# Attention scores and value products as four 64 by 64 tiles of TensorE

### Which function is being tuned?

```python
k_new = concat([keys @ Wk.T + bk, key_grid @ Wgk.T + bgk])   # per head: 64 x 333
v_new = concat([values @ Wv.T + bv, key_grid @ Wgv.T + bgv]) # per head: 333 x 64
att = einsum('bhqd,bhdk->bhqk', q, k_new) * scale
att = softmax(where(mask, -inf, att[..., :nk]) ++ att[..., nk:])
out = einsum('bhqk,bhkd->bhqd', att, v_new)
return out @ Wo.T + bo
```

### What was edited?

The scores of a tile become two matmuls, one for each 64 queries, and both heads together use the four quarters of the array. The product with the values is cut in two halves of 64 keys of each block of 128. One half is summed in `proj`, the other in the bank of the odd transposes, `prt[1]`. ScalarE copies the second sum to SBUF (`copy_output`), VectorE adds the first (`output_sum`), and the rounding and the remainder read the added result. Both come later in their engine's order: the rounding after the fourth exponential, the remainder after the weighing of the fourth score tile. The second transpose of a pair waits for the copy. The third block of keys is now always multiplied with all its 128 rows, so the unused rows of `v_s` are cleared once.

```diff
-                        pe.matmul(score[m][:, 0:NK], q_s[half(i), j % RING, t * P:t * P + P],
-                                  k_s[half(i), j % RING, :], start=True, stop=True).then_inc(score_full, 1)
+                    stand(pe, pe_stood)
+                    for c in range(2):
+                        for i in range(2):
+                            mm = pe.matmul(score[2 * t + i][half(c), 0:NK],
+                                           q_s[half(i), j % RING, t * P + c * DK:t * P + c * DK + DK],
+                                           k_s[half(i), j % RING, :], start=True, stop=True)
+                            if c == 1:
+                                mm.then_inc(score_full, 1)
...
             def queries(b, j):
-                wait(pe, o_ready, PAIRS * b + j - 1)
+                wait(pe, o_summed, PAIRS * b + j - 1)
...
+                if m == 1:
+                    wait(pe, o_copied, PAIRS * p + j)
...
+                stand(pe, pe_stood)
                 for k in range(3):
-                    rows = KT_TILES[k]
                     for i in range(2):
                         h = 2 * j + i
-                        mm = pe.matmul(proj[half(i), S:2 * S], v_s[0:rows, k, h * DK:h * DK + DK],
-                                       prob_t[0:rows, i, k, :], start=(k == 0), stop=(k == 2))
+                        for r, ps in enumerate((proj[:, S:2 * S], prt[1][:, 0:S])):
+                            mm = pe.matmul(ps[half(i), :], v_s[half(r), k, h * DK:h * DK + DK],
+                                           prob_t[half(r), i, k, :], start=(k == 0), stop=(k == 2))
                 mm.then_inc(out_full, 1)
...
+            def copy_output(b, j):
+                act.wait_ge(out_full, PAIRS * b + j + 1)
+                wait(act, o_summed, PAIRS * b + j)
+                act.activation(o_part[:, :], prt[1][:, 0:S], ACT.Copy).then_inc(o_copied, 1)
+
             def round_output(b, j):
-                act.wait_ge(out_full, PAIRS * b + j + 1)
-                act.activation(o_t[0][:, :], proj[:, S:2 * S], ACT.Copy).then_inc(o_rounded, 1)
+                act.wait_ge(o_summed, PAIRS * b + j + 1)
+                act.activation(o_t[0][:, :], o_sum[:, :], ACT.Copy).then_inc(o_rounded, 1)
...
+            def output_sum(b, j):
+
+                dve.wait_ge(o_copied, PAIRS * b + j + 1)
+                wait(dve, o_ready, PAIRS * b + j)
+                dve.tensor_tensor(o_sum[:, :], proj[:, S:2 * S], o_part[:, :], ALU.add).then_inc(o_summed, 1)
+
             def output_rest(b, j):
                 dve.wait_ge(o_rounded, PAIRS * b + j + 1)
-                dve.tensor_tensor(o_t[1][:, :], proj[:, S:2 * S], plain(o_t[0][:, :]), ALU.subtract
+                dve.tensor_tensor(o_t[1][:, :], o_sum[:, :], plain(o_t[0][:, :]), ALU.subtract
                                   ).then_inc(o_ready, 1)
...
                     if j == 0 and route:
-                        output_rest(p - 1, PAIRS - 1)
+                        output_sum(p - 1, PAIRS - 1)
                     if j > 0 and attend:
-                        output_rest(p, j - 1)
+                        output_sum(p, j - 1)
...
                         invert(p, j, 3)
                         weigh(p, j, 3)
+                    if j == 0 and route:
+                        output_rest(p - 1, PAIRS - 1)
+                    if j > 0 and attend:
+                        output_rest(p, j - 1)
...
+            pool.memset(v_s[:, 2, :], 0.0)
```

More of the change, by code:

```diff
@@ L436, in attention_and_router @@
         prob_t = sb("prob_t", [P, 2, 3, S])
+        o_part = sb("o_part", [P, S])
+        o_sum = sb("o_sum", [P, S])
         o_t = split("o_t", [P, S])
@@ L499, in attention_and_router @@
         prt_full, prob_t_ready = sem("prt_full"), sem("prob_t_ready")
-        out_full, o_rounded, o_ready = sem("out_full"), sem("o_rounded"), sem("o_ready")
+        out_full, o_copied, o_summed = sem("out_full"), sem("o_copied"), sem("o_summed")
+        o_rounded, o_ready = sem("o_rounded"), sem("o_ready")
         o_proj_full, o_proj_free = sem("o_proj_full"), sem("o_proj_free")
@@ L512, in attention_and_router @@
         dve_stood, pool_stood, sp_stood = sem("dve_stood"), sem("pool_stood"), sem("sp_stood")
+        pe_stood = sem("pe_stood")
         block = ctx.enter_context(nc.Block())
@@ L946, in period @@
                     if j == 0 and route:
+                        copy_output(p - 1, PAIRS - 1)
+                    if j > 0 and attend:
+                        copy_output(p, j - 1)
+                    if attend:
+                        exponential(p, j, 3)
+                    if j == 0 and route:
                         round_output(p - 1, PAIRS - 1)
@@ L949, in period @@
                         round_output(p, j - 1)
-                    if attend:
-                        exponential(p, j, 3)
                     others(p, j)
```

### What does the profiler show before the change?

The page is one execution under the profiler, slowest core; times in us unless marked ns, Lnnn a source line. Parts: engine busy times, 40 slices in busy tenths (PEclk is TensorE's granted clock), DMA queues, the critical chain, the costliest instruction groups (busy, mean ns, idle before and its releaser), DMA issues. The chain is left out here.

```text
span 2592.2 us, 64759 instructions
## 1 busy us (share of the span) xinstructions
PE 2499.6 (96%) x17680; PEld 2002.0 (77%) x17680; DVE 1675.4 (65%) x6261; ACT 1655.3 (64%) x4560; POOL 1468.1 (57%) x1446
## 2 busy tenths in 40 slices
PE   7979999999999999999999999999999999994998
PEld 6857777877777777777777777777777778773997
DVE  3335676666666666766666666676666766663775
ACT  3327666666666666666666666666666666663664
POOL 1125666666666666666666666666666666662122
PEclk9989999999999999999999999999999999996999
DMA  7661111111111111111111111111111111102341
GB/s 257 218 193 39 51 50 43 44 40 46 50 48 46 44 47 45 48 45 41 46 45 44 43 42 44 44 43 40 40 32 43 44 42 43 39 25 94 123 171 70
DMA packets 119967, 165.41 MB, mean 64 GB/s; under 512 B 55574, under 2 KB 69910, under 8 KB 117742
## 3 DMA queue, kind: packets, MB, share of 16 engines
q1 hardware_dynamic: 106350, 142.77, 18.5%
q0 software_dynamic: 6656, 11.93, 1.2%
q10 hardware_dynamic: 6912, 10.10, 1.1%
HBM read 115.83 MB, written 58.03 MB: 67 GB/s over the span
## 5 line engine op out<-in xcount | busy, mean ns | idle before, releaser
L1262 POOL TENSOR_SCALAR prob<-prob,inv_total 128x333 f32<-128x333 f32 x512 | 598.0, 1176 | 609.3 <-DVE inv_total L1009 609.3
L1003 DVE CUSTOM_DVE_ANT_0 masked<-score,mask_add 128x333 f32<-128x333 f32 x1024 | 475.7, 502 | 578.9 <-PE score L702 560.8
L887 ACT ACTIVATE prob<-masked,low 128x333 f32<-128x333 f32 x1024 | 575.9, 564 | 251.9 <-DVE low L1003 251.9
L894 ACT ACTIVATE prob_t<-prt 128x384 f32<-128x384 f32 x1024 | 474.6, 492 | 101.4 <-PE prt L726 98.9
L726 PE MATMUL prt<-consts,prob 128*128 128x128 f32 x3072 | 466.4, 274 | 6.8 <-POOL prob L1262 5.9
L740 PE MATMUL proj<-prob_t,v_s 128*64 128x256 f32 (+1 forms) x3072 | 388.6, 388 | 0.6 <-ACT prob_t L894 0.6
L726 PEld LDWEIGHTS prt<-consts,prob 128*128 128x128 f32 x3072 | 356.0, 141 | 28.4 <-issue 8.6
L702 PE MATMUL score<-k_s,q_s 64*128 64x333 f32 x2048 | 363.9, 468 | 0.0
L740 PEld LDWEIGHTS proj<-prob_t,v_s 128*64 128x64 f32 (+1 forms) x3072 | 198.0, 136 | 192.0 <-issue 117.2
L1236 POOL TENSOR_SCALAR mask_add<-mask_in 128x1024 bf16<-128x1024 uint8 x256 | 274.2, 1071 | 28.2 <-DMA mask_in<-in_mask 6.7
L1014 DVE TENSOR_SCALAR prob<-prob,inv_total 128x333 f32<-128x333 f32 x512 | 271.6, 530 | 18.2
(11 more groups left out here) (199 smaller groups left out, 5609.9 us busy)
## 6 DMA issues: line engine op xcount, KB each, us to landing
mask_in<-in_mask SPq DMA_DIRECT2D x128, 256.0 KB, 2.8
v_s<-gv_dram SPq DMA_DIRECT2D x64, 154.0 KB
k_s<-gk_dram SPq DMA_DIRECT2D x256, 38.5 KB, 1.8
gk_dram<-gk_out ACTq DMA_DIRECT2D x40, 231.0 KB, 4.0
slots_dram<-row SPq DMA_DIRECT2D x16, 514.0 KB, 8.8
slots_in<-slots_dram SPq DMA_DIRECT2D x8, 1028.0 KB, 5.7
gv_dram<-gv_out SPq DMA_DIRECT2D x16, 512.0 KB, 3.3
x_t_in<-in_x_t SPq DMA_DIRECT2D x32, 256.0 KB, 2.6
```

The lines of the kernel that those rows point to most:

```text
L887: act.activation(prob[:, m, 0:NK], masked[:, m, :], ACT.Exp, bias=low[:, c:c + 1], scale=-1.0, accum_out=total[:, c:c + 1]).then_inc(prob_ ...
L894: act.activation(prob_t[:, i, :, t * P:t * P + P], prt[m % 2][:, 0:PW].rearrange("p (k q) -> p k q", k=3), ACT.Copy).then_inc(prob_t_ready, 1)
L1003: dve.tensor_tensor_reduce(masked[:, m, :], score[m][:, 0:NK], mask_add[:, c % (4 * RING), :], -SCALE, 3e38, ALU.add, ALU.min, low[:, c:c ...
L1262: pool.tensor_scalar(prob[:, m, 0:NK], prob[:, m, 0:NK], inv_total[:, c:c + 1], None, ALU.mult).then_inc(pool_weighted, 1)
```

### What were the times without the change?

| | before |
|---|---|
| time of the profiled execution | 2593.98 us |
| its span | 2592.2 us |
| mean granted clock of TensorE | 0.987 |
| TensorE busy | 2499.6 us (96%) |
| VectorE busy | 1675.4 us (65%) |
| ScalarE busy | 1655.3 us (64%) |
| GpSimd busy | 1468.1 us (57%) |
| one score pass (64x333 moving), mean | 468 ns |
| one value pass (128x256 moving), mean | 388 ns |
| one transpose (128x128), mean | 274 ns |

### Did it help?

The edit cost 7.6% of the run time.

The changed kernel takes 2794.01 us, the median of four runs (2787.25 to 2798.63), against 2596.28 us for the kernel before. The ratio is 1.076, with a 95% interval of 1.074 to 1.078: 198 us, or 7.6%, slower.

What follows compares the result with a forecast made beforehand. TensorE, busy 96% of the span, was taken to bound the kernel. Waits of 3.1 us a batch, less 0.7 for gaps and some 0.3 absorbed, gave 2.1 us, times 31 steady batches 65 us: 2662 us, range 2605 to 2740.

Steps and rivals of the forecast that it cites:

- Four tiles stream no faster than two, and only the change of shape is saved: Score and value products: twice the matmuls need the same steps; only the shape-change gap goes, some 0.09 us, 0.7 a batch.
- The late remainder makes TensorE wait, 3.1 us a batch: Output projection: TensorE waits for the remainder, now behind the fourth weighing; 1.4 us third pair, 1.0 fourth, 0.7 second, seventh, eighth.
- Another 0.3 us was to be absorbed in the fourth pair: Scores of the fourth pair: a wait there is absorbed, which takes some 0.3 us a batch off the loss.
- The copy and the addition fit in idle time: ScalarE and VectorE: the added copy and addition fit in these engines' idle time, with no cost put on them.

### Why was the prediction wrong?

The prediction added 65 us, to 2662; the change added 198, to 2794. The main cause is the new place of the remainder, the low half of the output that TensorE's output projection needs. The change put it behind the weighing of the fourth score tile in VectorE's order, and TensorE then waited 129.7 us for it, where it had waited 0.9. Put back ahead of that weighing, with all else as changed, the kernel took 2683.5 us instead of 2794.0: 110.5 of the 198 us. The prediction had seen this cost, but sized it too small. What it had left out altogether is that VectorE's longer loop has its instructions loaded anew in each batch; that cost 55.7 us, and the forecast was 132 us too low.

Point by point:

- **Four tiles stream no faster than two, and only the change of shape is saved.** Right in kind: four passes start together, so twice the matmuls need the same steps. The size was too small, 0.19 us a pair and not 0.09: 0.15 between the products, 0.04 behind them. With the scores alone in the new shape the stretch from scores to values was 1.28 us, between 1.32 before and 1.17 with both, so 0.11 us came only when scores and values had one shape. The Trainium skill, "TensorEngine Tiling (Array Packing)", Key Properties, says that changing the tiling mode drains TensorE; the trace agrees, with those 0.11 us, though no run separates them from the value tiles themselves.
- **The late remainder makes TensorE wait, 3.1 us a batch.** Right in mechanism, too small. The waits that the profile lists were 0.83, 1.26, 1.41 and 0.53 us in the second, third, fourth and seventh pairs, 4.0 in all. The third had been put at 1.4, the fourth at 1.0, and the second, seventh and eighth together at 0.7. The step that failed is the length of the remainder, taken as 0.42 us because it had been that before. In its new place it took 680 ns on average: 0.94, 0.97 and 1.26 us in the second, fourth and seventh pairs, but 0.41 in the third. It now reads the sum from SBUF and no longer from PSUM, but that alone does not lengthen it, as its median stayed at 418 ns (424 before). The long ones ran beside GpSimd's additions or its mask conversion; the old place had only GpSimd's weighing beside it. Another 0.3 us was to be absorbed in the fourth pair. That pair became 1.56 us longer, no less than the 1.47 that the wait of 1.41 us, the 0.25 of the next point and the 0.19 saved by the tiles make together, so nothing was absorbed.
- **How the 3.1 us were counted.** The prediction counted each wait from the time at which the projection had started before. A listed wait begins later, when the last transpose has ended, but without a wait the next matmul starts while that transpose is still in the pipeline: before, the projection started 0.24 us behind the transposes, and these show 0.49 us from first start to end. So each wait costs some 0.25 us more than its entry, an estimate, and the 4.0 us are some 5.0 us when counted as the 3.1 were. The lengths of the pairs bear it out: with the remainder put back (the instruction loads gone in both kernels) the second, fourth and seventh pairs became shorter by 0.94, 1.62 and 0.79 us, where the entries were 0.83, 1.41 and 0.53.
- **The copy and the addition fit in idle time.** Right for the addition. In the seventh pair the third transpose waits 0.3 us for a copy of transposed values on ScalarE. That this comes from ScalarE's added copy was not tested by itself.
- **Missing from the sum: VectorE's program grew.** No term stood for this, and it cost 55.7 us. VectorE's loop body grew from 307 to 323 instructions and no longer stayed loaded, so that each steady batch brought new loads: 165 packets on the queue that loads instructions instead of 24. The first masking of a batch then started 2.55 us behind the scores on average instead of 1.02. Shown twice: 16 semaphore increments a batch added to VectorE's loop in the kernel before, and nothing else, brought 164 packets and 2622.5 us; 40 implied waits a batch left out of the changed kernel (312 instructions) took the loads away (25 packets) and gave 2738.3 us. The Trainium skill, "Runtime: NRT & Kernel Launch", Instruction fetch mechanics, says that a taken branch whose target is no longer in the engine's window has to fetch it by DMA before it can go on; the trace agrees, with a first masking behind the jump that is 1.5 us late on average.

With the remainder moved and the waits left out together the kernel took 2629.1 us: the two costs add up. The remaining 34 us over the kernel before lie in the third pair, which still waits for the remainder behind the router's layer norm, and in the seventh.

### What carries over to other kernels?

Before an engine's work is moved later in its fixed order, find who waits for the result and what stands between: here one step placed behind another cost more than twice what the tiles gave back (0.19 us times 256 pairs, 49 us). Price an instruction by what runs beside it in its new place, not by the length it had in the old one: here one that never took more than 0.43 us came to take up to 1.30. And where a loop's body grows, compare the instruction loads of the two profiles: a queue that was silent in the loop and now is not explains a late first instruction behind the jump, and a few waits that others imply can be all that has to go.

### What did the runs show of the hardware?

- A loop body that fits is not loaded again: the kernel before, with 307 instructions of VectorE from jump to jump, has no load on queue 14 between 370 and 2303 us, and the kernel with 312 has none in its steady batches either. With 323, loads of 8 KB come about five times a batch. Sixteen increments made that difference, and leaving out waits unmade it, so waits that stand as instructions count too. Where between 312 and 323 the limit lies was not measured.
- The same subtraction of 128x256 elements took 422 ns on average with one operand in PSUM and 680 ns with both in SBUF, but its median hardly moved (424 and 418 ns). In the changed kernel the 0.97 us one ran beside GpSimd's additions in SBUF, on GpSimd's timeline:

```profile
1395.46 2.92 POOL L1306 TENSOR_TENSOR row<-row,row_bias 128x256 f32<-128x256 f32 x4
```

The longest of the batch, in the seventh pair, ran beside GpSimd's mask conversion. These are GpSimd's timeline and VectorE's:

```profile
1421.87 1.22 POOL L1268 TENSOR_SCALAR mask_add<-mask_in 128x1024 bf16<-128x1024 uint8 x1
...
1422.10 1.26 DVE L1047 TENSOR_TENSOR o_t_lo<-o_sum,o_t_hi 128x256 fp32r<-128x256 f32 x1
```

It ended at 1423.36 us, 0.27 behind the conversion. All 102 remainders over 0.6 us in the changed kernel's trace are like this: each started while one of GpSimd's additions or mask conversions was under way and ended 0.26 to 0.29 us behind its end. That the two engines hinder each other there is argued from this overlap and was not tested by itself. Nor was it tested whether the operands in SBUF are needed for it, since the kernel before had only GpSimd's weighing beside its remainder.
